# Thirty-five unread products on TensorE in the prologue and the first half of a gated cross-attention block

## What was changed

A helper on TensorE multiplies the 128x128 identity (f16) by 512 columns of `wq_hi` (f16) into a PSUM place that nobody reads before it is written again. It is called for 9 products ahead of the first round of max units, for 2 after each max unit of the second round but one (7 x 2), and for 12 after the first score step of the first half. The wait for the copies of the last value projection out of `st_bank` moves ahead of the second round, since the products write `st_bank[1]`.

```diff
+            def keep_busy(dst, products):
+
+                for _ in range(products):
+                    pe.matmul(dst, ident16[:], wq_hi[:].rearrange("q t n -> q (t n)"), start=True, stop=True)
+
...
             pe.wait_ge(v_step, 4)
+            keep_busy(mx[1][:, 1, :], 9)
             for t in range(DT):
+                if t:
+                    pe.wait_ge(v_step, 2 * BATCH)
                 pe.wait_ge(k_stacked[t], 16 * K_STACK_DMAS)
                 for v in range(UNITS):
                     max_unit(0, t, v, v % 2)
...
                     if t == 1 and v == 1:
                         q_project(1, 1)
-            pe.wait_ge(v_step, 2 * BATCH)
+                    elif t:
+                        keep_busy(st_bank[1][:, :], 2)
             pe.wait_ge(v_fixed, 2)
...
                     for k in range(STEPS):
                         scores(c, t, k)
+                        if half == 0 and k == 0:
+                            keep_busy(st_bank[1][:, :], 12)
                         if k in MAX_STEPS and c + 1 < CHUNKS:
                             max_unit(c + 1, t, MAX_STEPS[k], 1 - k % 2)
```

## The computation

```python
x = x + tanh(g_xattn[0]) * xattn(layernorm(x), ctx_1024, mask, W_Q, b_Q, W_K, b_K, W_V, b_V, W_O, b_O)
x = x + tanh(g_ffn[0])   * ffn(layernorm(x), w_gate, w_up, w_down)
# xattn: softmax((q @ k.T) / sqrt(16), masked) @ v, per head, then @ W_O + b_O
# ffn:   (silu(x @ w_gate.T) * (x @ w_up.T)) @ w_down.T, weights int / 127
```

## Baseline

| what | value |
|---|---|
| median of 3 runs | 387.23 us (383.69 to 389.28) |
| the profiled execution | 387.86 us, span 386.2 us |
| its mean granted TensorE clock | 0.946 |
| TensorE matmul busy | 344.9 us (89%) x2406 |
| VectorE busy | 267.7 us (69%) x511 |
| ScalarE busy | 184.1 us (48%) x348 |
| GpSimd busy | 177.9 us (46%) x153 |

### Its profile

How to read it: one execution, slowest core, us unless ns; L and a number is a source line. 1 busy time by engine, 2 the same in 40 slices (tenths; PEclk the granted TensorE clock), 3 DMA queues, 4 the chain that set the end, 5 groups by cost and what they waited for, 6 DMA issues and landing times. The chain is left out here.

```text
span 386.2 us, 6497 instructions
## 1 busy us (share of the span) xinstructions
PE 344.9 (89%) x2406; PEld 156.5 (41%) x2406; DVE 267.7 (69%) x511; ACT 184.1 (48%) x348; POOL 177.9 (46%) x153
## 2 busy tenths in 40 slices
PE   0978469889999999999999999889999999999983
PEld 0544121223333333333323322535565655655652
DVE  3966753878768777778776662369898688784561
ACT  1344143565566665676655555054435344354340
POOL 5389653475686766777565253113413413210000
PEclk9998755799999999999999969999999999999997
DMA  7577663172742646364450300002042240440111
GB/s 210 166 193 203 144 151 83 34 180 67 160 115 65 159 138 138 86 159 98 138 129 2 57 2 2 0 0 58 0 110 68 42 109 8 103 102 9 54 57 58
DMA packets 60643, 35.32 MB, mean 91 GB/s; under 512 B 35833, under 2 KB 59817, under 8 KB 60609
## 3 DMA queue, kind: packets, MB, share of 16 engines
q1 hardware_dynamic: 59840, 34.46, 35.9%
q0 software_dynamic: 208, 0.15, 0.5%
q10 hardware_dynamic: 560, 0.26, 0.2%
HBM read 15.85 MB, written 11.60 MB: 71 GB/s over the span
## 5 line engine op out<-in xcount | busy, mean ns | idle before, releaser
L627 ACT ACTIVATE probs<-st_bank 128x512 f32<-128x512 f32 x160 | 93.1, 598 | 76.4 <-PE st_bank L932 63.9
L799 DVE TENSOR_REDUCE neg_max<-mx 128x4 f32<-128x616 f32 x128 | 97.7, 789 | 44.1 <-PE mx L917 44.0
L917 PE MATMUL mx<-k_stack,q_stack 49*128 49x154 f16 x512 | 57.6, 241 | 12.3 <-DMA q_stack<-q_scratch 6.7
L1417 DVE SCALAR_TENSOR_TENSOR n_hidden<-n_up_bank,n_silu 128x512 f32<-128x512 f32 x48 | 32.6, 681 | 28.5 <-PE n_up_bank L1444 24.6
L1368 ACT ACTIVATE n_silu<-n_gate_bank 128x512 f32<-128x512 f32 x48 | 28.0, 595 | 50.8 <-PE n_gate_bank L1444 50.8
L932 PE MATMUL st_bank<-q_stack,k_stack 50*128 50x512 f16 x128 | 45.2, 409 | 6.4 <-ACT probs L627 6.2
L1444 PE MATMUL n_gate_bank<-xt,w_gu 128*128 128x512 f16 x192 | 49.3, 379 | 1.8 <-PEq L339 1.8
L1444 PE MATMUL n_up_bank<-xt,w_gu 128*128 128x512 f16 x192 | 49.3, 379 | 0.0
L549 POOL TENSOR_TENSOR att<-tp,inv 128x512 f32<-128x512 f32 x16 | 16.9, 1059 | 50.6 <-DVE inv L817 50.6
L1400 DVE TENSOR_TENSOR n_h_lo<-n_hidden,n_h_hi 128x512 f16<-128x512 f32 x48 | 38.9, 810 | 0.8
L932 PEld LDWEIGHTS st_bank<-q_stack,k_stack 50*128 50x128 f16 x128 | 10.8, 95 | 69.7 <-ACT probs L627 42.7
(11 more groups left out here) (127 smaller groups left out, 460.3 us busy)
## 6 DMA issues: line engine op xcount, KB each, us to landing
q_stack<-q_scratch SPq DMA_DIRECT2D x32, 192.0 KB, 3.5
x_sb<-in_x_dram SPq DMA_DIRECT2D x8, 512.0 KB, 4.6
q_scratch<-q_hi SPq DMA_DIRECT2D x32, 128.0 KB
out_dram<-x_sb SPq DMA_DIRECT2D x7, 512.0 KB, 3.3
q_scratch<-q_lo SPq DMA_DIRECT2D x16, 128.0 KB
k_stack<-k_scratch SPq DMA_DIRECT2D x4, 240.0 KB, 4.4
wi_gu<-in_w_gate_t_dram SPq DMA_DIRECT2D x1, 768.0 KB, 4.3
wi_gu<-in_w_up_t_dram SPq DMA_DIRECT2D x1, 768.0 KB, 4.9
```

Of the source, the lines that this page charges most:

```text
L627: act.activation(probs[:, k, :], st_bank[k % 2][:, :], ACT.Exp, scale=EXP_SCALE).then_inc(exp_done, 1)
L799: dve.tensor_reduce(neg_max[:, t, :, UNIT_PAIRS * w:UNIT_PAIRS * (w + 1), tile], mx[v % 2][:, :, 0:UNIT_PAIRS * KEYS].rearrange("q r (a k) ...
L917: last = pe.matmul(mx[v % 2][:, r, KEYS * a:KEYS * a + KEYS], q_stack[rows, parity, p, P * tile:P * tile + P], k_stack[rows, p, b, 0:KEYS] ...
L1417: dve.scalar_tensor_tensor(hidden[:, h % 2, :], up_bank[use % FFN_BANKS][:, :], HIDDEN_SCALE * WEIGHT_SCALE / X_SCALE, silu[:, use % FFN_B ...
```

## Measured

New time over old: 1.0053, so slower.

| | before | after |
|---|---|---|
| median of 20 runs | 385.42 us (381.46 to 389.28) | 387.67 us (384.11 to 396.56) |
| ratio to before | | 1.0053, 95% interval 1.0028 to 1.0078 |
| profiled execution, span | 387.86 us, 386.2 us | 393.41 us, 391.7 us |
| its mean granted clock | 0.946 | 0.964 |
| TensorE matmul busy | 344.9 us x2406 | 351.6 us x2441 |

The clock rose and the time did not fall: it is 0.5% longer.

The account below looks back on a forecast made before the run. TensorE was taken to bound the attention stages, at half clock early on; gains of 6.5, 0.7 and 0.7 us, less 0.4 us of delay, gave 7.5 us and a forecast of 379.8 us, 8 in 10 between 376 and 386.

Parts of the forecast that it names:

- TensorE bounds the first halves at half clock: From 46.4 to 70.2 us, first half and start of second: clock 0.50, TensorE busy 19.7 of 23.8 us.
- full clock would be worth some 7.5 us there: Start through second half: gains of 6.5, 0.7 and 0.7 us, together 7.9, less 0.4 us of delay.
- The forecast of 11.2 us for the interval that took 17.7 us: First half's query projection to the second's, 52.4 to 70.1 us: about 11.2 us if the clock stays at full.
- TensorE stays the limit afterwards: After the speed-up TensorE still bounds the attention stages, so the whole 7.5 us counts on the path.
- 6.5 us forecast for the interval between the first two halves' projections: Between the query projections of the first and second halves: 17.7 us becomes about 11.2 us, 6.5 us gained.
- the clock stays at full: Condition for the first half: with 35 products filling waits, the clock stays full and 17.7 us becomes about 11.2 us.
- A delay of 0.4 us by the pair of products: Second round, after its first unit: two products delay the query projection and next stacked queries by about 0.4 us.
- the arrival of stacked queries at 50.1 us sets the pace of the start: Prologue: transfers ending at 38.6 and 50.1 us set its pace, so a faster prologue gains nothing more.
- The rival named for no gain: Longer wait before 38.6 us, clock falls, twelve products take 5.0 us in a 2.8 us wait, first half slow: 390 us.

## Afterwards

### Why the prediction was wrong

The main cause: at full clock TensorE did not stay the limit. It waited for ScalarE's exponentials and, more than before, for VectorE, which stopped for loads of x that came late; behind such waits it fell back to half clock. The half clock before the change had hidden this. From 46 to 94 us of the changed kernel's trace TensorE waits 4.5 us for VectorE's reductions (1.5 before) and 4.3 us for exponentials (3.7 before). VectorE waits 3.21 us (1.65 before) for the fifth chunk of x, TensorE 2.25 us behind it, and the interval from the first half's query projection to the second's takes 15.5 us; with that wait away it takes 10.8 us in one trace and 12.3 us in another.

The runs bear it out in three steps. With this chunk's statistics taken one half later, the products gave 0.9924 of the time before instead of 1.0053; moving the statistics without the products gave 0.9950. Half clock then came back in the next two halves, behind waits of 1.25 us for ScalarE's exponentials, 14.7 us for each interval. And with products in these waits and in the one ahead of the second round of row maxima (still 0.9923), the sixth chunk's load stopped VectorE for 2.92 us two halves later; issuing it earlier, and nothing else, gave 0.9751.

How much of the changed kernel's loss each wait has is less sure: both of its traces are of runs above its median, and in a trace without the first two of the fourteen products the fifth chunk held TensorE up by 0.24 us only, while half clock came back all the same behind a wait for an exponential.

- **That TensorE bounds the first halves at half clock, and that full clock would be worth some 7.5 us there: right in mechanism.** The forecast of 11.2 us for the interval that took 17.7 us was met with 10.8 us in one trace (12.3 us in another) once the statistics were out of the way. With the waits gone up to the fourth half, which took 61 unread products, the fifth chunk's statistics later and the sixth chunk's load earlier, the trace was 7.7 us ahead at that half's projection (85.5 against 93.2 us) and the time 2.5% shorter, more than 9 us; the rest fell later and was not followed up.
- **"TensorE stays the limit afterwards": this step failed.** It was taken from a profile in which TensorE ran at half speed and everything else had more time. Of the 6.5 us forecast for the interval between the first two halves' projections 2.2 us came in one trace and none in the other (17.7 us before, then 15.5 and 18.7 us). The wait of 1.65 us for the load stood in the trace before; it cost some 0.5% there (what moving the statistics gave without the products), and the prediction did not ask what it would become when the work around it took half as long.
- **That the clock stays at full: failed, for a reason of the same kind.** In the changed kernel's traces half clock comes back after waits that are left, ahead of the second round of row maxima (3.03 us) and in the first three halves. In these and the traces of its variants 10.8 to 11.1 us went from one query projection to the next without such a stretch, 12.3 to 14.8 us with one, and 15.2 to 18.7 us where VectorE had waited 1.68 us or more for a load ahead of it. The mean clock still rose, from 0.952 over 29 runs of the kernel before to 0.974 over 20 runs of the changed one, and its runs at 0.981 to 0.985 took 384.1 to 386.2 us, those at 0.969 to 0.973 387.7 to 391.5 us. Even the first of these are hardly faster than the kernel before at its median of 385.42 us: a higher mean clock alone did not bring the gain. The Trainium skill, in TensorE: Matmul & The Clock Gate, section HAM oscillation — how this bites in real kernels, tells of a kernel in which each wait for a DMA sends the clock down anew. The trace of the kernel with the sixth chunk still loaded late agrees: 2.04 and 0.40 us of waiting behind that load, and then eight value products in 1.93 us instead of 1.06.
- **A delay of 0.4 us by the pair of products ahead of the query projection in the second round: mis-sized.** From the second round's first unit to the first score step went 8.05 us before and 10.6 us after: the wait ahead of the round had grown from 1.50 to 3.03 us, so the pair and the projection ran at half clock. Yet the pair was not the main loss: without it the ratio was 1.0017 (0.9976 to 1.0057). With the wait ahead of the round filled by 13 products, and so at full clock throughout, the same stretch took 8.6 us without the pair.
- **That the arrival of stacked queries at 50.1 us sets the pace of the start: failed.** It is not a fixed date; those queries are projected behind the same pair, their transfer was issued at 49.06 instead of 46.07 us, and they came about 3 us later.
- **The rival named for no gain foresaw the longer wait ahead of the second round and the clock's fall behind it, but not the rest.** It had the twelve products ahead of the first half's row maxima at half clock and a slow first half, for 390 us. The twelve took 2.76 us, as at full clock; the time was lost later, behind VectorE and the exponentials.

Not tried: the earlier load with the 35 products alone, without the products that fill the other waits. So it is open how much of the 2.5% needs those. One of the six runs of the kernel with all these edits took 414.75 us at a mean clock of 0.850, so it is open too how surely the gain comes.

### What to carry to other kernels

When a stretch runs slow because of the clock, its waits are measured at that speed: before counting on full clock, list what each engine waits for there, and ask when the loads behind it would be needed at twice the pace. Products that fill a wait hold the clock only up to the next wait; follow the chain to its end, also through the short ones: here waits of 1.25 us, and once of 0.81 and 0.40 us, were enough to lose the gain, and it came when from 46 to 94 us no wait over 0.5 us was left. Loads that a queue issues in program order, behind transfers that wait for results, belong early: issuing one of them some 20 us sooner took the ratio from 0.9923 to 0.9751.

### What the runs showed of the hardware

- Waits of 2.04 and 0.40 us in otherwise busy work were followed by half clock (eight value products in 1.93 us instead of 1.06 us, with the sixth chunk loaded late). A wait of 1.25 us was followed by half clock in some places (with the statistics moved, 83.97 us: 1.93 us for eight) and not in others (in the changed kernel, 74.24 us: 1.07 us for eight).
- Half clock outlasted the idle time by different lengths. Behind the fifth chunk's load TensorE worked at 1.2 GHz with hardly a pause for 4.8 us in the first trace of the changed kernel and for over 12.8 us in the second. In the kernel before, the clock stayed at 1.2 GHz from 46.4 to 70.2 us although TensorE was busy for 19.7 of those 23.8 us.
- Unread products of 512 columns are cheap where they fill a wait: twelve take 2.76 us at full clock, and took 4.46 us in a kernel where the clock had fallen.
